# Key bias as a row of the projection matrix, and one copy for tokens and keys

## The diff under test

The key matrix gets a 65th row, which holds the bias (zeros in the second layer), and the key projection contracts all 65 rows of the context tile. The buffers of the transposed tokens and of the keys become the two parts of one tile XK, and one copy evacuates B6's columns 0 to 204 into it. The copy waits first for the query matmul and the key mask of two tiles before. The bias tile keeps only the query's column, loaded with 4 bytes per row instead of 8.

```diff
-        wk = [sb(f"wk{l}", [DC, D]) for l in range(2)]
+        wk = [sb(f"wk{l}", [DC + 1, D]) for l in range(2)]
...
-        bqk = [sb(f"bqk{l}", [D, 2]) for l in range(2)]
+        bq = [sb(f"bq{l}", [D, 1]) for l in range(2)]
...
-        xnT = [sb(f"xnT{i}", [D, P]) for i in range(2)]
+        XK = [sb(f"XK{i}", [D, P + LK]) for i in range(2)]
+        xnT, KT = ([XK[i][:, c0:c1] for i in range(2)] for c0, c1 in ((0, P), (P, P + LK)))
...
-        KT = [sb(f"KT{i}", [D, LK]) for i in range(2)]
...
                     act.wait_ge(s["pre_done"], g.t + 1)
                     later(act, s["q_done"], g.t - 1)
-                    nc.scalar.activation(xnT[tile.par][:], B6[:, 0:P], ACT.Copy)
                     later(act, s["kbd_ready"], g.t - 1)
-                    nc.scalar.activation(KT[tile.par][:], B6[:, P:P + LK], ACT.Identity,
-                                         bias=bqk[l][:, 1:2]).then_inc(s["xk_evac"], 1)
+                    nc.scalar.activation(XK[tile.par][:], B6[:, 0:P + LK], ACT.Copy).then_inc(s["xk_evac"], 1)
...
-                    nc.tensor.matmul(B6[:, P:P + LK], wk[l][:], ctxT[tile.par][0:DC, KM:KM + LK], start=True,
+                    nc.tensor.matmul(B6[:, P:P + LK], wk[l][:], ctxT[tile.par][:, KM:KM + LK], start=True,
                                      stop=True).then_inc(s["pre_done"], 1)
...
-                    nc.tensor.matmul(B6[:, 0:P], wq[l][:], xnT[tile.par][:], start=True, stop=True).then_inc(s["q_done"], 1)
+                    nc.tensor.matmul(B6[:, 0:P], wq[l][:], xnT[tile.par], start=True, stop=True).then_inc(s["q_done"], 1)
...
+        "wq0": a["L0_xattn_Wq"], "wk0": np.concatenate([a["L0_xattn_Wk"], a["L0_xattn_bk"][None]]), "wv0": a["L0_xattn_Wv"], "wo0": a["L0_xattn_Wo"],
+        "bq0": a["L0_xattn_bq"][:, None], "bv0": a["L0_xattn_bv"][None], "bo": np.tile(a["L0_xattn_bo"], (P, 1)),
+        "wq1": a["L1_xattn_Wq"].T, "wk1": np.concatenate([wkv[:D].T, np.zeros((1, D), f)]), "wv1": wkv[D:].T, "wo1": a["L1_xattn_Wo"].T,
```

More of the change, by code:

```diff
@@ L457, in _ @@
                 if l == 0:
-                    for dst, src in [(bqk[0][:], dram["bqk0"]), (wq[0][:], dram["wq0"]), (wva[0][0:DC, :], dram["wv0"]),
+                    for dst, src in [(bq[0][:], dram["bq0"]), (wq[0][:], dram["wq0"]), (wva[0][0:DC, :], dram["wv0"]),
                                      (wva[0][DC:DC + 1, :], dram["bv0"])]:
@@ L504, in _ @@
                 nc.gpsimd.memset(wva[l][:], 0.0)
-                nc.gpsimd.memset(bqk[l][:], 0.0)
+                nc.gpsimd.memset(bq[l][:], 0.0)
             for i in range(2):
@@ L739, in q_evac @@
                         rows = slice(32 * q, 32 * q + 32)
-                        cp = nc.scalar.activation(QZ[tile.par][rows, q, :], B6[rows, 0:P], ACT.Identity, bias=bqk[l][rows, 0:1])
+                        cp = nc.scalar.activation(QZ[tile.par][rows, q, :], B6[rows, 0:P], ACT.Identity, bias=bq[l][rows, 0:1])
                     cp.then_inc(s["q_evac"], 1)
@@ L2017 @@
         "ctxT": np.concatenate([ctxT[..., :KM]] * 2 + [ctxT[..., KM:]] * HH, 2),
-        "wq0": a["L0_xattn_Wq"], "wk0": a["L0_xattn_Wk"], "wv0": a["L0_xattn_Wv"], "wo0": a["L0_xattn_Wo"],
-        "bqk0": np.stack([a["L0_xattn_bq"], a["L0_xattn_bk"]], 1), "bv0": a["L0_xattn_bv"][None], "bo": np.tile(a["L0_xattn_bo"], (P, 1)),
-        "wq1": a["L1_xattn_Wq"].T, "wk1": wkv[:D].T, "wv1": wkv[D:].T, "wo1": a["L1_xattn_Wo"].T,
+        "wq0": a["L0_xattn_Wq"], "wk0": np.concatenate([a["L0_xattn_Wk"], a["L0_xattn_bk"][None]]), "wv0": a["L0_xattn_Wv"], "wo0": a["L0_xattn_Wo"],
+        "bq0": a["L0_xattn_bq"][:, None], "bv0": a["L0_xattn_bv"][None], "bo": np.tile(a["L0_xattn_bo"], (P, 1)),
+        "wq1": a["L1_xattn_Wq"].T, "wk1": np.concatenate([wkv[:D].T, np.zeros((1, D), f)]), "wv1": wkv[D:].T, "wo1": a["L1_xattn_Wo"].T,
         "w1": a["L0_ffn_W1"].transpose(1, 0, 2).reshape(D, EXPERTS * DFF),
```

## What the kernel has to compute

```python
qh = (layernorm(x) @ Wq + bq)          # 32 x 128 tokens, width 128, 16 heads of 8
kh = (ctx @ Wk + bk)                   # 32 x 77 rows of width 64; the second layer has no biases
vh = (ctx @ Wv + bv)
attn = softmax(qh @ kh^T / sqrt(8))
x = x + tanh(g) * ((attn @ vh) @ Wo + bo)
```

## Where the time went without the edit

| | us |
|---|---|
| time, median of 3 | 801.73 (801.56 to 808.94) |
| the profiled execution | 800.57, its slowest core's span 798.1 |
| cores 0 to 3, spans | 789.1, 794.2, 793.7, 798.1 |
| cores 4 to 7, spans | 769.9, 771.4, 770.1, 766.3 |
| TensorE busy | 681.6 (85%) |
| VectorE busy | 557.8 (70%) |
| ScalarE busy | 434.1 (54%) |
| GpSimd busy | 410.5 (51%) |
| the chain that ended last | TensorE 61%, VectorE 16%, issue 8%, ScalarE 8% |

### Its profile

The page is one execution under the profiler, slowest core; times in us unless marked ns, Lnnn a source line. Parts: engine busy times, 40 slices in busy tenths (PEclk is TensorE's granted clock), DMA queues, the critical chain, the costliest instruction groups (busy, mean ns, idle before and its releaser), DMA issues.

```text
span 798.1 us, 21032 instructions; the slowest of 8 cores (766.3 to 798.1 us)
## 1 busy us (share of the span) xinstructions
PE 681.6 (85%) x6600; PEld 582.3 (73%) x6600; DVE 557.8 (70%) x2040; ACT 434.1 (54%) x1177; POOL 410.5 (51%) x666
## 2 busy tenths in 40 slices
PE   4999999999985089999994898998998999918988
PEld 2787877877774089999993677777777777706978
DVE  2778788788865456666653778787787886389762
ACT  2777777777862034444441667767777776111121
POOL 5333666766665555555535556666766642301521
PEclk9999999999987579999997999999999999856576
DMA  3212143220100023232261121221101100000000
GB/s 83 52 50 70 42 86 60 53 54 16 20 16 11 13 57 72 71 73 69 69 58 36 44 66 54 69 65 41 29 23 30 28 17 2 1 0 1 1 7 7
DMA packets 38402, 32.32 MB, mean 40 GB/s; under 512 B 8998, under 2 KB 32295, under 8 KB 38295
## 3 DMA queue, kind: packets, MB, share of 16 engines
q1 hardware_dynamic: 30930, 21.33, 10.8%
q0 software_dynamic: 6368, 8.89, 5.9%
q10 hardware_dynamic: 997, 0.77, 0.4%
HBM read 23.78 MB, written 7.18 MB: 39 GB/s over the span
## 4 chain that ended last, share of the span: by engine, by line
PE 61%; DVE 16%; issue 8%; ACT 8%; another core or an unknown queue 3%; DMA 2%; POOL 1%; SPq 0%; DVEq 0%; ACTq 0%; POOLq 0%
PE S L930 12%; PE S L1117 8%; PE B L1128 8%; ACT G L740 5%; PE PT L947 5%; DVE E L1367 3%; PE B L901 3%; PE B L1241 3%; PE PT L1241 3%; PE B L910 2%; DVE mx L1356 2%; PE B L911 2%; PE PT L944 2%; PE B L977 2%
## 5 line engine op out<-in xcount | busy, mean ns | idle before, releaser
L930 PE MATMUL S<-Kbd,G 128*128 128x308 f32 x512 | 164.8, 446 | 19.8 <-ACT G L740 16.8
L930 PEld LDWEIGHTS S<-Kbd,G 128*128 128x128 f32 x512 | 89.7, 195 | 45.7 <-ACT G L740 22.5
L740 ACT ACTIVATE G<-B,bqk 32x128 f32<-32x128 f32 x256 | 91.8, 359 | 54.2 <-PE B L920 48.3
L770 ACT ACTIVATE PTs<-PT 128x512 f32<-128x512 f32 (+1 forms) x192 | 95.2, 524 | 28.2 <-PE PT L947 26.1
L1367 DVE TENSOR_TENSOR E<-S,mx 128x512 f32<-128x512 f32 (+1 forms) x256 | 108.5, 466 | 0.2
L612 POOL DMA_INDIRECT Xg<-x_rows,order x71 | 72.6, 1022 | 66.4 <-PE PT L1106 56.3
L1356 DVE TENSOR_REDUCE mx<-S 128x8 f32<-128x616 f32 x128 | 100.0, 781 | 8.8 <-PE S L930 8.3
L571 POOL TENSOR_TENSOR Kbd<-KT,hmask 128x308 f32<-128x308 f32 x64 | 45.1, 704 | 92.8 <-ACT KT L720 92.3
L748 ACT ACTIVATE E<-E 128x616 f32<-128x616 f32 x128 | 85.2, 709 | 4.2 <-DVE E L1367 2.7
L969 PE MATMUL B<-Vbd,PTs 128*64 128x18 f32 x2048 | 80.5, 211 | 2.9 <-issue 2.9
L969 PEld LDWEIGHTS B<-Vbd,PTs 128*64 128x64 f32 x2048 | 71.4, 137 | 11.6 <-issue 4.3
(11 more groups left out here) (230 smaller groups left out, 1345.4 us busy)
## 6 DMA issues: line engine op xcount, KB each, us to landing
y_rows<-ysb SPq DMA_DIRECT2D x71, 64.0 KB
w<-in_w SPq DMA_DIRECT2D x16, 256.0 KB
ctxT<-in_ctxT SPq DMA_DIRECT2D x64, 58.0 KB
X<-in_x SPq DMA_DIRECT2D x8, 256.0 KB, 4.4
x_rows<-shared SPq DMA_DIRECT2D x32, 64.0 KB, 3.3
Xg<-x_rows,order POOLq DMA_INDIRECT x71
id_rows<-ids,row_u POOLq DMA_INDIRECT x64
YG<-y_rows,slot_i POOLq DMA_INDIRECT x64
```

The source lines that it names most:

```text
L740: cp = nc.scalar.activation(QZ[tile.par][rows, q, :], B6[rows, 0:P], ACT.Identity, bias=bqk[l][rows, 0:1])
L770: nc.scalar.activation(PTs[q][0:rows, 0:blocks, :], PTB[b][0:rows, 0:blocks * P].rearrange("p (h n) -> p h n", h=blocks), ACT.Copy).then_i ...
L930: mm = nc.tensor.matmul(SB[b][:, q % 2, 0:QH * LK], QZ[tile.par][:, q, :], Kbd[tile.par][:].rearrange("p h k -> p (h k)"), start=True, sto ...
```

## Forecast, written ahead of the run

The prediction took TensorE to bound the first layer and a ring through TensorE, ScalarE's copies and VectorE the second; 801.7 less 1 less 4 is 796.7 us, so 797 us, range 789 to 803.

## Timing with the edit

Change in run time: -3.0%.

| | before | after |
|---|---|---|
| time, median (range), us | 805.34 (801.56 to 809.3), 4 runs | 781.6 (780.71 to 781.74), 4 runs |
| ratio, 95% interval | | 0.9702 (0.9638 to 0.9767) |
| the profiled execution, us | 800.57 | 781.62 |
| median span of the quicker four cores, us | 770.0 | 749.9 |
| median span of the slower four cores, us | 794.0 | 775.0 |

A forecast was written before the change was run, and what follows sets the result against it.

The forecast's parts named there:

- TensorE's part: Key projection on TensorE: contracting 65 rows instead of 64 should cost no column more; no term in the sum.
- a shorter copy gains about 1 us there: First layer: VectorE waits for the value copy only 10 times, 2.6 us at most, mostly hidden by TensorE; counted 1 us.
- The copy's length: ScalarE's one copy of 205 columns: about 341 ns, from 0.83 ns per column between copies of 128 and 512 columns.
- Its worth: ScalarE, one copy for two instructions: 0.257 us less per tile, 16.4 us over 64 tiles, as the ceiling.
- 4 us in the second attention: Second layer: 21 steps where TensorE waits for VectorE, times 0.257, 5.4 us; part lost to the next wait, counted 4.
- the ring: Second layer: TensorE, the two ScalarE copies, VectorE, back to TensorE; closes on TensorE in 21 steps, 11.3 us of waits.
- The way to the slower side: GpSimd's transfers start 0.257 us earlier; 29 second-layer steps each losing 0.4 us give 813 us; slower by over 1%: 0.09.
- its two terms: The sum's gains: 1 us in the first layer, 4 us in the second.

## Afterwards

### Why the prediction was wrong

**The measured outcome.** 781.6 us, ratio 0.9702, where 797 us and a range of 789 to 803 were forecast. Most of the gain came from the side of the change that had been given no price at all: the key product's 65 rows instead of 64, on TensorE. With the rows alone, and two evacuations per tile as before, the kernel took 787.43 us against 801.86 (ratio 0.9829, 0.9797 to 0.9861), and the whole change in the same set of runs 785.77 us (ratio 0.9818, 0.9755 to 0.9881). With the single copy alone it took 797.11 us against 801.95 (ratio 0.9955, 0.9915 to 0.9994). The forecast of 797 us priced the copy and nothing else, and it is what the copy alone gave.

**The step that failed: TensorE's part was put at nothing.** The prediction said that TensorE contracts 65 rows instead of 64, "which should cost no column more", and its sum has no term for it. That no column was added is true, and it stopped one question short: what did the 64 rows cost? The key product was the only one of the step with 64 rows; the transposes around it have 128, the value products 65. The timeline of the kernel before, core 7, TensorE's loads and products and ScalarE's copies (start us, us, engine, line, operation, names, rows*columns):

```profile
49.04 0.27 PE L899 MATMUL B<-ident,xn 128*128 128x128 f32 x1
49.24 0.29 PEld L901 LDWEIGHTS B<-ctxT,wk 64*128 64x128 f32 x2 [0.17 <-issue]
49.24 0.44 PE L901 MATMUL B<-ctxT,wk 64*128 64x77 f32 x2
49.62 0.18 PEld L944 LDWEIGHTS PT<-ident,E 128*104 128x104 f32 x2
49.62 0.43 PE L944 MATMUL PT<-ident,E 128*104 128x128 f32 x2
49.72 0.28 ACT L718 ACTIVATE xnT<-B 128x128 f32<-128x128 f32 x1 [0.49 <-PE B L901]
...
49.88 0.49 PE L947 MATMUL PT<-ident,E 128*128 128x128 f32 x3
49.90 0.32 ACT L720 ACTIVATE KT<-B,bqk 128x77 f32<-128x77 f32 x1
50.10 0.21 ACT L730 ACTIVATE Vbd<-B 64x64 f32<-64x64 f32 x1
```

and the same place in the kernel after, core 7, there one of the slower four; its step here is 6.62 us as well (key masks at 41.23 and 47.85 us):

```profile
46.94 0.27 PE L897 MATMUL B<-ident,xn 128*128 128x128 f32 x1
46.94 0.30 PEld L899 LDWEIGHTS B<-ctxT,wk 65*128 65x128 f32 x2
47.05 0.34 PE L899 MATMUL B<-ctxT,wk 65*128 65x77 f32 x2
47.12 0.24 PEld L942 LDWEIGHTS PT<-ident,E 128*104 128x104 f32 x2
47.23 0.38 PE L942 MATMUL PT<-ident,E 128*104 128x128 f32 x2
...
47.43 0.34 ACT L719 ACTIVATE XK<-B 128x205 f32<-128x205 f32 x1 [0.30 <-PE B L899]
47.45 0.60 PE L945 MATMUL PT<-ident,E 128*128 128x128 f32 x4
47.67 0.45 ACT L728 ACTIVATE Vbd<-B 64x64 f32<-64x64 f32 x2
```

With 65 rows the key weights load at 46.94, in the very moment in which the product ahead of them starts, and the two products behind start 0.11 us after their loads. With 64 rows the load starts 0.20 us after the product ahead of it has started (idle 0.17, put down to "issue"), product and load start together, and the next load, for 128 rows again, comes late as well, together with its product at 49.62. From start to start: transpose to key product 0.20 us against 0.11; key product to the next transpose 0.38 against 0.18; that one to the next 0.26 against 0.22. That is 0.09 + 0.20 + 0.04 = 0.33 us per tile, and 64 times 0.33 is 21.1 us. That is the most that the rows can give, were every step to pass it on in full. With the rows alone the steps of both attentions on one of the quicker cores became 17.6 us shorter in all (219.4 to 209.7 and 210.5 to 202.6 us from first to last key mask), and the quicker four cores went from 770.5 to 752.6 us. That the whole change gave 20.1 us on the quicker four is therefore the rows and some of the copy, and not the 21.1 us of the rows by themselves. The weight load's own duration is no part of it: medians 186 ns with 64 rows, 192 with 65. The Trainium skill, page "TensorE: Matmul & The Clock Gate", section "LDWEIGHTS (loading the stationary operand)", says that a load's time goes by its columns and not by its rows; these two medians agree. What differs is when the load starts. That the price lies in going from more than 64 rows to 64 and back, and not in each 64-row product, was shown by giving the two value products, which follow each other, 64 rows in the kernel after: the loads moved apart on the way in (0.33 for 0.22 us) and on the way out (0.41 for 0.22), not between the two, and the step grew from 6.62 to 6.86 us. The kernel took 799.1 us, 0.993 of the kernel before, so 64 rows in two products that the copy of tokens and keys does not touch took most of the gain away again.

**The reading that could have told it.** The trace of before had it: an idle stretch of 0.17 us ahead of the key weights' load, put down to "issue", once in each of 64 tiles (11.3 us in all on core 7). The timeline above shows it as "[0.17 <-issue]"; the prediction gave it no price. By groups it stands in the first attention (40 to 280 us) of before as 4.6 us, and after the change that group has no idle time at all:

```profile
L901 PEld LDWEIGHTS B<-ctxT,wk 64*128 64x128 f32 x54 | 7.9, 184 | 4.6 <-issue 4.6
```

```profile
L899 PE MATMUL B<-ctxT,wk 65*128 65x77 f32 x54 | 9.2, 252 | 0.0
L899 PEld LDWEIGHTS B<-ctxT,wk 65*128 65x128 f32 x54 | 8.2, 191 | 0.0
```

**That TensorE runs almost without a gap in the first attention, so that a shorter copy gains about 1 us there: right.** With the copy alone the first attention's step near 50 us stayed at 6.95 us, and from first to last key mask one of the quicker cores took 218.4 us instead of 219.4. The same sentence should have led to the right place: where TensorE sets the step, what its stream loses counts, and the change touched one of its products.

**The copy's length: right. Its worth: overstated.** 341 ns were forecast for 205 columns, 344 were measured. But 0.257 us per tile was the difference of durations (277 + 321 - 341 ns), and ScalarE's instructions overlap: before, the value copy started 50.10 - 49.72 = 0.38 us after the first evacuation; after, 47.67 - 47.43 = 0.24 us after the copy. So 0.14 us per tile is what a follower gained there. The two instructions of before overlapped their followers by 0.28 - 0.18 = 0.10 and 0.32 - 0.20 = 0.12 us. By the Trainium skill, page "ScalarE: Activation LUTs", section "What ACT_TABLE_LOAD costs", back-to-back activations overlap by about 93 ns; the trace's 0.10 and 0.12 us are near it.

**4 us in the second attention, by a ring from TensorE through ScalarE's copies and VectorE back to TensorE: the size fits the copy alone, the ring is not shown.** With the copy alone the slower four cores went from 795.2 to 790.5 us and the quicker four from 770.3 to 769.9 (medians over the runs). With the rows there already, the copy brought the slower four nothing (778.2 us without it, 779.1 with it) and the quicker four 3.6 us (752.6 to 749.0). So in the whole change the 4 us of the ring cannot be found on the cores that set the time. There VectorE's waits for the value copy did go, from 29 to 4, but TensorE's waits for VectorE were 24 where 21 stood before. That the forecast of 797 us met the time of the copy alone does not show its two terms, and is in part luck. The term was read off a trace of one of the slower cores. On core 7, one of the quicker ones, the wait for the value copy in the same stretch of before (430 to 660 us) was:

```profile
DVE Vbd L1376 <- ACT Vbd L730: 7.1, 12, 1.4
```

**The way to the slower side, GpSimd's transfers falling on VectorE's work at a worse moment: not seen.** Both groups of cores became quicker, by 20.1 and 19.0 us.

**What stays open.** Why a load starts late on the way to 64 rows and on the way back was not traced further: the runs show when it starts, not what holds it. That two value products of 64 rows cost 0.24 us per step near 50 us and the key product 0.33 was not taken apart. Only 64, 65, 104 and 128 rows were run, so what fewer than 64 rows cost is not shown. The 0.33 us per step was followed on quicker cores; on the slower four only the gain in the whole span is known, 794.5 to 778.2 us with the rows alone. Why the copy helps the slower four when it comes alone and the quicker four when the rows are there was not traced. And why four of the cores need some 25 us more than the other four, before and after, was not tried; the four were cores 4 to 7 in one set of runs and cores 0 to 3 in another, whatever the kernel.

### What to carry to other kernels

Before pricing a change of a product's shape, look at what the old shape costs in its place: the starts of the weight loads before and after it, and any idle time put down to "issue" that comes once per tile. Here a 64-row product between products of 128 rows cost TensorE 0.33 us each time, and one more row, of zeros or of the bias, took it away; the operand's row of ones was already there. Where products of 64 rows must stay, put them next to each other: the one pair that was tried paid once and not twice. And take an evacuation's worth from the starts of the instructions behind it, not from the sum of durations.

### What the hardware showed that had not been expected

- A weight load for 64 rows behind a product of 128 rows started 0.20 us after that product's start, one for 65 rows in the same moment (49.04 to 49.24 us against 46.94 to 46.94).
- Two 64-row products in a row cost nothing extra between them (loads 0.22 us apart, 0.23 with 65 rows); the price is paid on entering (0.33 us instead of 0.22) and on leaving (0.41 instead of 0.22).
- Adding a row to the contraction made the kernel faster: ratio 0.9829 for the row alone.
